# A second place for the keys, and latents in pieces behind the first transposes

## The diff under test

- Keys: batch 0 has its three pieces in `k16`, batch 1 its piece 0 in the fourth place of `k16` and the other two in a new tile `k_apart`. The three pieces are asked for at slots 1, 4 and 7 of the batch, after the scores of the batch before the last are done; before, piece 0 was asked for at slot 2, and pieces 1 and 2 at slot 11, each behind the last scores that used its place. The order of the pieces in a batch's last tile becomes the plain one.
- Latents: eight loads of 512 KB, at slots 28, 32, ..., 56 of the first pass, in place of one load of 4096 KB ahead of all slots.
- Magnitudes of batch 1: read back at slot 24 instead of 8; VectorE works out the scales at slot 36 instead of 28.
- `w_raw` and the tile for the magnitudes exchange their places in memory.

```diff
     def key_place(self, b, c):
-        return b if c == 0 else c + 1
+        return self.k_apart[:, :, c - 1, :] if b and c else self.k16[:, :, self.NC if b else c, :]

     def key(self, eng, g, b, c):
-        eng.dma_start(self.k16[:, :, self.key_place(b, c), :],
+        eng.dma_start(self.key_place(b, c),
                       self.k_s[bass.ds(g, 1), b, :, :, c * CW:(c + 1) * CW].rearrange("o l d t -> d (o l) t"))\
             .then_inc(self.s_k[c], 16)
...
+        loads.k_apart = sb("k_apart", [P, 2, NCH - 1, CW], F16)
...
-        def chunks(n, i):
-            return (1, 2, 0) if n % GRP == GRP - 1 and i == QT - 1 else (0, 1, 2)
...
+        ACC_AT = {2 * KT + 4 + 4 * i: i for i in range(NB * QT)}
...
-                    if s == start + 2:
-                        sp.wait_ge(s_score, tiles(k, start - HALF - 1))
-                        loads.key(sp, k, b, 0)
-                    if s == start + LAG_S - 1:
-                        for c in range(1, NCH):
-                            sp.wait_ge(s_score, tiles(k, start - NCH + c - 1))
+                    for c in range(NCH):
+                        if s == start + 1 + 3 * c:
+                            sp.wait_ge(s_score, tiles(k, start - HALF - 1))
                             loads.key(sp, k, b, c)
...
-                if isinstance(k, int) and k == 0 and s == 8:
+                if isinstance(k, int) and k == 0 and s == 2 * KT:
                     spread.from_dram(sp, 1)
+                if isinstance(k, int) and k == 0 and s in ACC_AT:
+                    i = ACC_AT[s]
+                    sp.dma_start(acc[:, i, :], x[i * P:(i + 1) * P, :]).then_inc(s_acc, 16)
...
-            sp.dma_start(acc[:, :, :], x.rearrange("(t p) d -> p t d", p=P)).then_inc(s_acc, 16)
             run(0)
...
-                        c = chunks(n, i)[e % NCH]
+                        c = e % NCH
...
-                    if k == 0 and s == 2 * KT + 4:
+                    if k == 0 and s == 3 * KT:
                         spread.scales(dve, 1)
...
-                                dve.wait_ge(s_acc, 16)
+                                dve.wait_ge(s_acc, 16 * NB * QT)
```

More of the change, by code:

```diff
@@ L685, in __init__ @@
         self.o_first = take(arena_b, 2 * SQ).rearrange("p (h q) -> p h q", h=2)
+        self.k_apart = None
         self.k_s, self.v_s, self.q_s = k_s, v_s, q_s
@@ L719, in first, with attention @@
             self.value(eng, 0, 0, m)
-def attention(nc, sems, stores, banks, small, score_scale, spread, e32, loads, wo, x, wr_t, acc, ident, p16, stage, hgw, norm, s_wr):
+def attention(nc, sems, stores, banks, small, score_scale, spread, e32, w_raw, loads, wo, x, wr_t, acc, ident, p16, stage, hgw, norm, s_wr):
     NCH = SK // CW
@@ L760, in sem @@
             return sems.enter_context(nc.semaphore(name))
-        k16, q16, v16, v_raw, o_lo = loads.k16, loads.q16, loads.v16, loads.v_raw, loads.o_lo
+        q16, v16, v_raw, o_lo = loads.q16, loads.v16, loads.v_raw, loads.o_lo
         wo_hi = sb("wo_hi", [P, GRP, D], F32R)
@@ L765, in attention @@
         o_rest = sb("o_rest", [P, NB * GRP - 2, SQ], F32R)
-        w_raw = sb("w_raw", [P, CW])[:, :]
+        loads.k_apart = sb("k_apart", [P, 2, NCH - 1, CW], F16)
+        spread.all[1] = sb("vx_all1", [P, P])[:, :]
         oraw = sb("oraw", [P, SQ])[:, :]
@@ L1053, in run @@
                             pe.wait_ge(loads.s_elo, banks[t * NCH + c])
-                        kc, qs = loads.key_place(b, c), slice(i * P, (i + 1) * P)
+                        keys, qs = loads.key_place(b, c), slice(i * P, (i + 1) * P)
                         split_matmul(nc, ps_s[:, t % 2, c, :], q16[:, r, 0, qs], q16[:, r, 1, qs],
-                                     k16[:, 0, kc, :], k16[:, 1, kc, :], True, True).then_inc(s_score, 1)
+                                     keys[:, 0, :], keys[:, 1, :], True, True).then_inc(s_score, 1)
                     if wo_part(k, s):
@@ L1169, in largest @@
                 dve.wait_ge(s_score, tiles(k, t * NCH + i))
-                nc.vector.reduce_max(mx[:, t % 2, i:i + 1], ps_s[:, t % 2, chunks(t // QT, t % QT)[i], :], AX.X)\
+                nc.vector.reduce_max(mx[:, t % 2, i:i + 1], ps_s[:, t % 2, i, :], AX.X)\
                     .then_inc(s_max, 1)
@@ L1516, in cross_attention_and_experts @@
             v_raw = early.enter_context(nc.sbuf_tensor("v_raw", [P, KT * DH], F32))
-            vx_all = early.enter_context(nc.sbuf_tensor("vx_all1", [P, P], F32))
+            w_raw = early.enter_context(nc.sbuf_tensor("w_raw", [P, CW], F32))[:, :]
         arena_a = outer.enter_context(nc.sbuf_tensor("arena_a", [P, DC * SC], F32R))
@@ L1528, in cross_attention_and_experts @@
         spread = Spread(nc, outer, 2.0 ** -15)
-        spread.all[1] = vx_all[:, :]
         loads = Loads(nc, outer, kq16, v16, v_raw, arena_b, k_s, v_s, q_s)
@@ L1538, in cross_attention_and_experts @@
             s_wr = ctx.enter_context(nc.semaphore("c_wr"))
-            second = attention(nc, outer, stores, banks, small, score_scale, spread, e32, loads, wo, x_rows, wr_t, acc, ident, p16,
+            second = attention(nc, outer, stores, banks, small, score_scale, spread, e32, w_raw, loads, wo, x_rows, wr_t, acc, ident, p16,
                                stage, hgw, norm, s_wr)
```

## What the kernel has to compute

```python
def _L0_xattn_ref(latents, context, Wq, Wk, Wv, Wo, q_norm_w, k_norm_w):
    kv = jnp.concatenate([context, latents], axis=1)          # (2, 1536, 1024)
    q = rms_norm(heads(latents @ Wq), q_norm_w)               # 32 heads of 128
    k = rms_norm(heads(kv @ Wk), k_norm_w)                    # 8 heads of 128
    v = heads(kv @ Wv)
    scores = jnp.einsum('bhgqd,bhkd->bhgqk', qg, k) * scale
    probs = jax.nn.softmax(scores, axis=-1)
    out = jnp.einsum('bhgqk,bhkd->bhgqd', probs, v)
    return out.reshape(bsz, q_len, -1) @ Wo

x = x + _L0_xattn_ref(_layernorm(x), ctx_4096, ...)
x = x + _L0_ffn_ref(_layernorm(x), A, B, Wr)                  # top 16 of 64 experts, rank 16
```

## Where the time went without the edit

| | before |
|---|---|
| median of 3 runs | 2587.26 us (2587.01 to 2592.89) |
| the profiled execution | 2583.99 us, span 2582.2 us |
| TensorE matmul busy | 2488.0 us (96%) |
| VectorE busy | 1720.5 us (67%) |
| ScalarE busy | 1353.2 us (52%) |
| DMA queue 1 (loads and transposes) | 68.3% of 16 engines' span |
| load of the latents (`acc<-in_x`), 4096 KB, issue to landing | 12.9 us |
| store of the magnitudes (`v_x<-vx`), 0.5 KB, issue to landing | 17.4 us |
| a piece of keys (`kq<-k_s`), 256 KB, issue to landing | 3.9 us (median of 48) |
| a transpose (`pt<-rows`), issue to landing, 900 to 960 us | 4.0 us (median of 15) |

### Its profile

How to read it: one execution, slowest core, us unless ns; L and a number is a source line. 1 busy time by engine, 2 the same in 40 slices (tenths; PEclk the granted TensorE clock), 3 DMA queues, 4 the chain that set the end, 5 groups by cost and what they waited for, 6 DMA issues and landing times. The chain is left out here.

```text
span 2582.2 us, 31902 instructions
## 1 busy us (share of the span) xinstructions
PE 2488.0 (96%) x10944; PEld 1577.6 (61%) x10944; DVE 1720.5 (67%) x3125; ACT 1353.2 (52%) x1998; POOL 564.3 (22%) x488
## 2 busy tenths in 40 slices
PE   7999999999999968999999999999999999999999
PEld 6888888888888823444444444444444444446777
DVE  6421366535551168888888888888888888884742
ACT  4321254334441167777777777677777777771210
POOL 1210022222220013214214232132132132321421
PEclk9999999999999989999999999999999999999999
DMA  7742499657882289989999999899899999992411
GB/s 219 162 118 82 91 238 225 159 127 163 194 196 66 82 187 206 195 159 199 184 183 187 178 186 193 165 201 191 158 200 186 186 188 177 191 175 61 127 54 37
DMA packets 1169314, 417.92 MB, mean 162 GB/s; under 512 B 1046784, under 2 KB 1125120, under 8 KB 1169152
## 3 DMA queue, kind: packets, MB, share of 16 engines
q1 hardware_dynamic: 1022944, 369.59, 68.3%
q10 hardware_dynamic: 146208, 46.29, 7.2%
HBM read 138.94 MB, written 46.14 MB: 72 GB/s over the span
## 5 line engine op out<-in xcount | busy, mean ns | idle before, releaser
L1162 DVE SCALAR_TENSOR_TENSOR rows<-e,small,rows 128x512 f16<-128x512 f32 (+1 forms) x512 | 592.7, 1158 | 56.0 <-ACT rows L1135 44.2
L1170 DVE TENSOR_REDUCE small<-ps_s 128x1 f32<-128x512 f32 x768 | 523.1, 681 | 57.1 <-PE ps_s L53 53.3
L1124 ACT ACTIVATE e<-ps_s,small 128x1536 f32<-128x1536 f32 x256 | 417.4, 1630 | 266.2 <-DVE small L1201 264.6
L1135 ACT ACTIVATE rows<-e,small 128x512 f16<-128x512 f32 (+1 forms) x512 | 449.9, 925 | 64.2 <-DVE small L1182 53.6
L51 PE MATMUL ps_s<-kq 128*128 128x512 f16 x768 | 293.9, 383 | 39.6 <-ACT e L1124 20.4
L51 PE MATMUL ps_o<-pt,v 128*128 128x512 f16 x768 | 299.2, 390 | 12.1 <-DMA pt<-rows 12.1
L51 PE MATMUL ps_u<-w_hi,kvx_hi 128*128 128x512 f32 x768 | 299.0, 389 | 0.0
L53 PE MATMUL ps_u<-w_hi,kvx_lo 128*128 128x512 f32 x768 | 298.8, 389 | 0.0
L52 PE MATMUL ps_u<-w_lo,kvx_hi 128*128 128x512 f32 x768 | 298.8, 389 | 0.0
L52 PE MATMUL ps_s<-kq 128*128 128x512 f16 x768 | 293.9, 383 | 0.0
L53 PE MATMUL ps_s<-kq 128*128 128x512 f16 x768 | 293.8, 383 | 0.0
(11 more groups left out here) (153 smaller groups left out, 3696.5 us busy)
## 6 DMA issues: line engine op xcount, KB each, us to landing
stage_a<-in_w_kvq SPq DMA_DIRECT2D x48, 1024.0 KB, 5.9
q_s<-t ACTq DMA_DIRECT2D x128, 128.0 KB, 4.3
kq<-q_s SPq DMA_DIRECT2D x64, 256.0 KB, 3.3
w_raw<-in_wo SPq DMA_DIRECT2D x64, 256.0 KB, 3.5
k_s<-t ACTq DMA_DIRECT2D x96, 128.0 KB, 2.2
v_s<-e_v ACTq DMA_DIRECT2D x48, 256.0 KB, 2.3
kq<-k_s SPq DMA_DIRECT2D x48, 256.0 KB, 3.9
v_raw<-v_s SPq DMA_DIRECT2D x48, 256.0 KB, 3.5
```

Of the source, the lines that this page charges most:

```text
L1124: nc.scalar.activation(e32[:, t % 2, :, :].rearrange("p c q -> p (c q)"), ps_s[:, t % 2, :, :].rearrange("p c q -> p (c q)"), ACT.Exp, bia ...
L1135: nc.scalar.activation(p16[:, t % 2, 0, part.start * CW:part.stop * CW], e32[:, t % 2, part, :].rearrange("p c q -> p (c q)"), ACT.Copy, s ...
L1162: nc.vector.scalar_tensor_tensor(p16[:, t % 2, 1, part.start * CW:part.stop * CW], e32[:, t % 2, part, :].rearrange("p c q -> p (c q)"), r ...
L1170: nc.vector.reduce_max(mx[:, t % 2, i:i + 1], ps_s[:, t % 2, chunks(t // QT, t % QT)[i], :], AX.X)\
```

## Forecast, written ahead of the run

The prediction took TensorE to bound the kernel nearly throughout attention. From 2587.3 us it subtracted 14 (keys), 11 (earlier transposes) and 2 (clock), and added 5 (later transposes): 2565 us, range 2555 to 2577.

## On the chip

Faster: a run takes 0.8% less time than it did.

The kernel after takes 2567.41 us (median of 4 runs, 2564.49 to 2569.74) against 2587.14 us (4 runs, 2584.29 to 2592.89): the ratio is 0.992 with a 95% interval of 0.9901 to 0.994, or 16 to 26 us less, worked out as 2587.14 times the interval's distance from 1. The profiled execution took 2567.26 us, with a span of 2565.5 us against 2582.2.

The account below looks back on a forecast made before the run.

Parts of the forecast that it names:

- The keys: In attention, TensorE's 17.9 us of waits for keys in 15 half turns should all go; 14 us counted as gained.
- The earlier transposes: At the start of attention, with latents and magnitudes loaded later, the first transposes go about 11 us sooner; 11 us gained.
- The clock: At the start of attention, where TensorE's granted clock was 0.67, 2 us more gained for the clock.
- The latents' transfers: Latents' 12.9 us of transfer and eight issues move into slots 28 to 56 between transposes; 5 us charged for later transposes.
- The start as a whole: Start of attention: 11 us for earlier transposes and 2 for the clock, less 5 for later transposes; 8 us gained.
- The way to the other side: First group's DMA engines lack room, 13 us return, key waits become other waits: near 2597 us; called unlikely, slower given 0.04.

## Afterwards

### Why the prediction was right, and where a size was off

The main cause of the measured outcome: TensorE waited 17.9 us, in 15 waits of a single run, for keys that SyncE asked for about 4 us ahead of their use (3.7 to 4.3 us in the batches looked at) and that took 3.9 us to land. With a second place they are asked for at slots 1, 4 and 7 and used from slot 12 on, and the waits are gone. With this part of the change alone the kernel took 2569.36 us against 2586.85 (ratio 0.9935, 0.9921 to 0.995), and the whole change took 2567.41 us. With the second place but the old slots for the loads it took 2583.69 us against 2586.12, with 19.3 us of waits for keys.

- **The whole.** The forecast was 2565 us in a range of 2555 to 2577, as a sum of 14 us for the keys, 11 us for the earlier transposes, 2 us for the clock and 5 us lost to later transposes. The measured 2567.41 us lies 2.4 us above it. That it came so near is in part luck: the start of attention was put about 4 us too high, and the keys, by the ratio, 2.8 us too low.
- **The keys: right in mechanism, and in size as far as these runs tell.** The prediction took 14 of the 17.9 us, on the ground that TensorE would meet VectorE's additions and the exponentials sooner. The keys alone brought 16.8 us by the ratio, with 12.9 and 20.4 as bounds, so 14 isn't refuted. The ground was another: with the keys alone the waits for the additions stayed at 9.7 us and those for the exponentials went from 20.4 to 19.0, but those for the transposes went from 12.1 to 15.6. In the stretch where TensorE is busy 97 to 98% of the time, 1300 to 2400 us (1069.90 of 1100 us before, 1077.80 after), nearly all of a wait taken from it is gain; what comes back comes back in the filling, as attention starts (905 to 1100 us).
- **The earlier transposes: right at first, but not kept.** The first transpose was issued 12.8 us sooner (913.62 for 926.40) and the first values came 10.9 us sooner (934.0 for 944.9), as counted. The sum then took the full 11 us as lasting, and that is the step that did not hold. How long a lead lasts is read at the loads of queries, which both kernels have in the same slots: even with no load of the latents at all it goes from 10.9 us at the first to 7.5 at the seventh, as TensorE, earlier at work, waits 15.8 us for transposes from 900 to 1100 us where it waited 11.9 before. (The rows of ScalarE show a slip beside this: the high half for the first transpose is its work, done at 913.4; only the low one is VectorE's, done at 916.4.)
- **The clock: the gain didn't come.** 2 us were counted for a better clock. In 920 to 940 us the granted clock rose from 0.67 to 0.72, but over 905 to 1030 us it went from 0.88 to 0.86. From 905 us to the seventh load of queries, about the same work in both kernels, TensorE was idle for 31.3 us and before for 36.5, but its matmuls were busy for 128.8 us and before for 125.4. So 5.2 us of waiting were saved and 3.4 lost to slower matmuls, which leaves the lead of 1.8 us. That the new start itself slowed them isn't shown: with the keys alone and the old start they were busy for 128.2 us.
- **The latents' transfers: near.** They were charged 5 us. With the latents left out, the kernel takes 2560.21 us, 7.2 us below the kernel after by the medians and 4.7 us by the ratios (0.9902 and 0.992), so 5 us isn't refuted. With them the lead over the kernel before falls from 9.67 us at the first load of queries to 1.83 at the seventh; without them it falls from 10.9 to 7.5. The DMA engines of the kernel before were at 0.93 to 1.09 of their time in each 20 us from 940 to 1000 us, so little of a transfer of 12.9 us put there could be hidden. The cost shows as 2.9 us more of waiting for transposes from 900 to 1100 us (18.7 us against 15.8), and in part as slower matmuls (128.8 us busy against 126.6 up to the seventh load of queries).
- **A term that was missing.** The keys of the second batch are now fetched among the pieces of latents, at 970.68 to 982.28 us. With the same new start but the keys as before, TensorE waits 13.8 us for transposes from 900 to 1100 us and not 18.7, but also 3.9 us for these keys. That the earlier fetches delay the transposes is the likely reading; no run isolates it.
- **The start as a whole.** It was worth 8 us by the prediction (11 + 2 - 5) and brought 3.6 us alone by the ratio 0.9986 (0.9975 to 0.9997, which is 0.8 to 6.5 us), or 5.7 us by the medians. With the latents back in one load ahead of the transposes, and only the magnitudes' read back and scales moved, the kernel takes 2565.91 us, the same as the change. With the keys alone it took 2569.36. So what the start gains is most likely that SyncE no longer stands in line for the magnitudes from 908.46 to 925.89 us; the intervals of these two overlap, so this is argued more than shown. Where the transfer is put makes no difference that these runs show.
- **The way to the other side.** The prediction named, as the strongest, that all 13 us of the start return and the key waits turn into others, for 2597 us. Of the first half most happened. The second did not, since the keys' waits lie behind 1030 us for all but 2.8 us, where the transposes land in time: TensorE's waits for transposes from 1100 us on are 0.2 us before and 2.0 us after. Both halves together would only have given back the gain, and the prediction had no term for most of the 10 us beyond that.

The Trainium skill says in "DMA: Bandwidth & Descriptors", section "Anatomy of one DMA — SWDGE (gpsimd) path", that a wait on a semaphore happens in the engine that issues, before dispatch, and not in the DMA engines. By that rule everything behind SyncE's wait for the magnitudes stands still, and the trace agrees: in the kernel before SyncE issues nothing between 908.46 and 925.89 us, while ScalarE had written the high half for the first transpose at about 913.4.

The same page of the Trainium skill, "DMA: Bandwidth & Descriptors", says in the section "Queues, rings and completion order" that each DMA engine takes the descriptors of a ring in order. This agrees with the 17.4 us that the 0.5 KB of magnitudes took behind the latents, against 8.1 us with nothing of theirs ahead, and with the 13.2 us that the first transpose took where it was issued behind them.

What stays open: the profiled runs differ by up to 4.2 us in what comes behind the last load of queries (298.3 us in the kernel before, 301.0 in the kernel after, 299.3 to 302.5 in the others). The idle time of TensorE there is nearly the same (15.9 us before, 15.7 after); it is its busy time that differs, 282.4 us against 285.2, at a mean granted clock of 0.99 and 0.98. Why the clock was lower is not shown. It is the kernel before whose profiled execution is shortest there, so its profile shows 2.7 us less of the gain than the leads do.

### What to carry to other kernels

A load into a place that is freed just before it is needed can't have a lead. Here a second place paid only once the load was also issued earlier, by more than its time to landing. In the stretch where TensorE was busy all the time, such a wait of a microsecond at every turn of the loop was worth nearly its full sum; in the filling, with the DMA engines near the full share and the clock not steady, a lead of 11 us was worth 4 to 6. Before moving a transfer out of an engine's way, look at the DMA share of the stretch that it goes to: here it was near 1, the time came back, and cutting the transfer into pieces did not help. And in a queue of one engine, a wait for a small transfer's landing holds up all that stands behind it; put the wait far behind the issue.

### What was not expected of the hardware

- A store of 0.5 KB (128 partitions by 4 bytes, SBUF to DRAM) takes 8.1 us to land at the start of attention with no large load ahead of it (7.1 to 7.7 us in three of the other kernels), about twice the 3.9 us of a 256 KB load of keys; behind 4096 KB it takes 17.4 us.
- Loads that nobody is waiting for aren't free: the latents land in 12.9 us as one load, and the kernel is 5.7 us slower for them as one load and 7.2 us as eight pieces (which land in 4.7 us each, median of 8), or 5.4 and 4.7 us by the ratios.
- Not all that is saved in waiting is gained where the granted clock isn't steady: with the start moved alone, TensorE was idle for 6.8 us less from 905 us to the seventh load of queries, and the lead there was 3.4 us, its matmuls being busy for 128.8 us and not 125.4. Single profiles of kernels with the same start differ by 2.8 us in this busy time, so the size is uncertain.
